# Attention over edge chunks: a maximum scan that adds its penalty after the maximum, one difference, two relus on ScalarE

**Profile.** The page is one execution under the profiler, slowest core; times in us unless marked ns, Lnnn a source line. Parts: engine busy times, 40 slices in busy tenths (PEclk is TensorE's granted clock), DMA queues, the critical chain, the costliest instruction groups (busy, mean ns, idle before and its releaser), DMA issues. The chain is left out here.

```text
span 5995.6 us, 56686 instructions
## 1 busy us (share of the span) xinstructions
PE 2904.4 (48%) x11892; PEld 1748.5 (29%) x11892; DVE 3956.9 (66%) x7151; ACT 1422.4 (24%) x3210; POOL 4457.6 (74%) x4025
## 2 busy tenths in 40 slices
PE   0777777777731111111157850001333344459998
PEld 0344444444421010110135540001111122234444
DVE  7899999999976555555547765554444232258886
ACT  1444444444420000000000000000111111125555
POOL 6777777777767888888767767776777677678882
PEclk9999999999999999999999999999999999999999
DMA  5322222222222222222211112222222222265552
GB/s 212 91 56 55 58 56 55 59 55 59 56 66 29 37 29 37 29 29 36 21 12 17 17 21 32 32 32 28 38 38 37 28 33 36 34 148 161 158 147 81
DMA packets 471728, 337.72 MB, mean 56 GB/s; under 512 B 319855, under 2 KB 426592, under 8 KB 471038
## 3 DMA queue, kind: packets, MB, share of 16 engines
q0 software_dynamic: 177360, 78.71, 13.2%
q1 hardware_dynamic: 240264, 235.20, 12.9%
q10 hardware_dynamic: 54054, 23.29, 1.4%
HBM read 190.56 MB, written 152.56 MB: 57 GB/s over the span
## 5 line engine op out<-in xcount | busy, mean ns | idle before, releaser
L646 PE MATMUL p_w<-att_ef,att_w 17*128 17x512 f32 x784 | 704.6, 1075 | 269.1 <-DVE att_mxv L759 246.3
L862 POOL DMA_INDIRECT l_nodes<-ms_total,ms_to x392 | 614.7, 1568 | 135.0 <-issue 121.9
L607 POOL DMA_INDIRECT att_nodes<-att_rows,att_end x392 | 530.1, 1352 | 130.9 <-issue 108.2
L893 PE MATMUL p_ms<-one_only,ms_same_before 128*128 128x49 bf16 x392 | 85.6, 218 | 1068.8 <-DVE ms_same_before L982 1068.8
L1667 POOL DMA_INDIRECT final_nodes<-fs_rows,end_f x392 | 415.5, 1060 | 140.8 <-issue 118.8
L1293 POOL DMA_INDIRECT g_rows<-t3b_rows,g_idx x392 | 416.1, 1061 | 136.1 <-issue 125.6
L589 POOL DMA_INDIRECT att_xsr<-x_and_h,att_xsi x392 | 410.3, 1047 | 143.2 <-issue 119.1
L847 POOL DMA_INDIRECT ms_a<-att_nodes,ms_idx x392 | 395.9, 1010 | 138.1 <-issue 104.5
L1293 POOL DMA_INDIRECT g_rows<-t3a_rows,g_idx x392 | 397.4, 1014 | 134.3 <-issue 124.6
L1293 POOL DMA_INDIRECT gf_rows<-t_rows,gf_idx x392 | 389.9, 995 | 133.6 <-issue 124.9
L1058 POOL DMA_INDIRECT el_rows<-l_nodes,el_idx x392 | 378.4, 965 | 138.8 <-issue 123.9
(11 more groups left out here) (338 smaller groups left out, 7826.4 us busy)
## 6 DMA issues: line engine op xcount, KB each, us to landing
final_nodes<-att_zeros SPq DMA_DIRECT2D x98, 512.0 KB, 2.7
ng_f<-final_nodes SPq DMA_DIRECT2D x56, 896.0 KB
ms_srow<-in_src_rows SPq DMA_DIRECT2D x28, 896.0 KB
x_and_h<-ft_row ACTq DMA_DIRECT2D x14, 896.0 KB
att_pen<-pen_row SPq DMA_DIRECT2D x98, 128.0 KB
t3c_rows<-g_row SPq DMA_DIRECT2D x28, 448.0 KB
fs_rows<-t3c_rows POOLq DMA_DIRECT2D x24, 448.0 KB, 5.6
ft_x<-in_x SPq DMA_DIRECT2D x14, 448.0 KB
```

What stands on the lines that cost most here:

```text
L607: nc.gpsimd.indirect_dma_start(out=d["a0"][:, :], out_offset=bass.IndirectOffsetOnAxis(ap=end_idx[:, k, t:t + 1], axis=0), in_=rows[:, k, ...
L646: mm = nc.tensor.matmul(p_w[u][:, q, :], weights[:, (2 * q + u) * P:(2 * q + u + 1) * P], ef[:, k, :], start=True, stop=True)
L862: nc.gpsimd.indirect_dma_start(out=d["a1"][:, :], out_offset=bass.IndirectOffsetOnAxis(ap=to_idx[:, g, t:t + 1], axis=0), in_=total[:, g, ...
```

**Starting point.**

- median of 3 runs: 6002.2 us (5999.04 to 6005.44)
- profiled execution, its time: 5997.35 us
- profiled execution, its span: 5995.6 us
- GpSimd (POOL) busy: 4457.6 us, 74%
- VectorE (DVE) busy: 3956.9 us, 66%
- TensorE (PE) busy: 2904.4 us, 48%
- ScalarE (ACT) busy: 1422.4 us, 24%
- granted TensorE clock, all 40 slices: 9 tenths or more

**Computes.**

```python
w_m = (efeat @ W_msg + b_msg).reshape(E, in_f, -1)
w_a = (efeat @ W_attn + b_attn).reshape(E, in_f, -1)
h_src = feat[src][:, :, None]
e1 = w_m * h_src
e2 = w_a * h_src
seg_max = jax.ops.segment_max(e2, dst, num_segments=N)
ex = jnp.exp(e2 - seg_max[dst])
denom = jax.ops.segment_sum(ex, dst, num_segments=N)
attn = ex / denom[dst]
ft = jax.ops.segment_sum(e1 * attn, dst, num_segments=N)
return ft.sum(axis=1)
```

**Patch.** The penalty stands at the last edge of a run and no longer at the first, and the scan takes the maximum before it adds the penalty, so that the scan's previous element is the old maximum with the penalty already in it. The two exponents, each the smaller of zero and plus or minus one difference, are formed by two relus on ScalarE (exp(-relu(-d)) and exp(-relu(d))) in place of two subtractions from the new maximum. ScalarE takes the exponentials of a chunk before it copies the source rows of the next. The row `pen` is read once per half, by the scan.

```diff
-            ts(pen[:], starts[:], PEN, None, ALU.mult).then_inc(pen_in, 1)
+            ts(pen[:], m["ends"][:], PEN, None, ALU.mult).then_inc(pen_in, 1)
...
             def exponentials(c, u):
-                act.wait_ge(args_in, 2 * c + u + 1)
-                nc.scalar.activation(ex[:, u], arg[:, u, 1], ACT.Exp).then_inc(exp_done, 1)
-                nc.scalar.activation(p_keep[u][:], arg[:, u, 0], ACT.Exp).then_inc(exp_done, 1)
+                act.wait_ge(diff_in, 2 * c + u + 1)
+                nc.scalar.activation(over_by[:, u, 0], diff[:, u], ACT.Relu, scale=-1.0).then_inc(over_in, 1)
+                nc.scalar.activation(over_by[:, u, 1], diff[:, u], ACT.Relu).then_inc(over_in, 1)
+                act.wait_ge(over_in, 4 * c + 2 * u + 1)
+                nc.scalar.activation(ex[:, u], over_by[:, u, 0], ACT.Exp, scale=-1.0).then_inc(exp_done, 1)
+                act.wait_ge(over_in, 4 * c + 2 * u + 2)
+                nc.scalar.activation(p_keep[u][:], over_by[:, u, 1], ACT.Exp, scale=-1.0).then_inc(exp_done, 1)
...
-                if at(1):
-                    place_sources(*at(1))
                 exponentials(c, 0)
                 exponentials(c, 1)
                 if at(1):
+                    place_sources(*at(1))
                     take_spread(*at(1), 0)
                     take_spread(*at(1), 1)
...
-                    tt(mxv[:, u, 1:3], p_w[u][:], hb[:, u:u + 1].to_broadcast([P, 2, W]), ALU.mult).then_inc(x_done, 1)
+                    tt(mxv[:, u], p_w[u][:], hb[:, u:u + 1].to_broadcast([P, 2, W]), ALU.mult).then_inc(x_done, 1)
...
-                    st.did(scan(now[u][:, 1:W + 1], pen[:, k], mxv[:, u, 1], was[u], ALU.add, ALU.max))
+                    scan(now[u][:, 1:W + 1], mxv[:, u, 0], pen[:, k], was[u], ALU.max, ALU.add).then_inc(top_in, 1)
                 st.wait()
-                st.did(tt(mxv[:, 0, 0], now[0][:, 0:W], pen[:, k], ALU.add))
-                tt(mxv[:, 1, 0], now[1][:, 0:W], pen[:, k], ALU.add).then_inc(pen_read, 1)
-                st.wait()
-                tt(arg[:, 0], mxv[:, 0, 0:2], now[0][:, 1:W + 1].rearrange("p (o x) -> p o x", o=1).to_broadcast([P, 2, W]),
-                   ALU.subtract).then_inc(args_in, 1)
-                v.wait_ge(pen_read, c + 1)
-                tt(arg[:, 1], mxv[:, 1, 0:2], now[1][:, 1:W + 1].rearrange("p (o x) -> p o x", o=1).to_broadcast([P, 2, W]),
-                   ALU.subtract).then_inc(args_in, 1)
+                for u in range(2):
+                    v.wait_ge(top_in, 2 * c + u + 1)
+                    tt(diff[:, u], mxv[:, u, 0], now[u][:, 0:W], ALU.subtract).then_inc(diff_in, 1)
```

More of the change, by code:

```diff
@@ L489, in attention @@
     hs, hb = sb("att_hs", [P, 2, C, D * D]), sb("att_hb", [P, 2, W])
-    mxv = sb("att_mxv", [P, 2, 3, W])
-    arg, ex = sb("att_arg", [P, 2, 2, W]), sb("att_ex", [P, 2, W])
+    mxv = sb("att_mxv", [P, 2, 2, W])
+    diff, over_by, ex = sb("att_diff", [P, 2, W]), sb("att_over", [P, 2, 2, W]), sb("att_ex", [P, 2, W])
     top = sb("att_top", [P, 2, 2, W + 1])
@@ L506, in attention @@
     consts, state_in, zeros_in, filled, own = one("consts", "state_in", "zeros_in", "filled", "own")
-    hs_in, hb_out, hb_in, w_out, x_done, pen_read = one("hs_in", "hb_out", "hb_in", "w_out", "x_done", "pen_read")
-    args_in, exp_done, part_in, den_in, log_in, inv_in = one("args_in", "exp_done", "part_in", "den_in", "log_in", "inv_in")
+    hs_in, hb_out, hb_in, w_out, x_done, top_in = one("hs_in", "hb_out", "hb_in", "w_out", "x_done", "top_in")
+    diff_in, over_in, exp_done, part_in, den_in, log_in, inv_in = one("diff_in", "over_in", "exp_done", "part_in", "den_in", "log_in", "inv_in")
     ratio_in, out_in, rows_in, endi_in = one("ratio_in", "out_in", "rows_in", "endi_in")
@@ L545, in loads @@
                 sp.dma_start(ef[:, k, :], io["ef_t"][:, cols(c * W, W)]).then_inc(ef_in[k], DMA)
-                since(sp, pen_read, c - 1)
+                since(sp, top_in, 2 * c - 2)
                 if not isinstance(c, int):
@@ L744, in _ @@
             for u in range(2):
-                nc.vector.memset(top[:, u, 1, W:W + 1], 0.0).then_inc(state_in, 1)
+                nc.vector.memset(top[:, u, 1, W:W + 1], PEN).then_inc(state_in, 1)
                 nc.vector.memset(den[:, u, 1, W - 1:W], 0.0).then_inc(state_in, 1)
@@ L777, in _ @@
                     v.wait_ge(exp_done, 4 * c + 2 * u + 1)
-                    tt(part[:, u], mxv[:, u, 2], ex[:, u], ALU.mult).then_inc(part_in, 1)
+                    tt(part[:, u], mxv[:, u, 1], ex[:, u], ALU.mult).then_inc(part_in, 1)
                     v.wait_ge(exp_done, 4 * c + 2 * u + 2)
@@ L1905, in _ @@
                     tt(agg0[:], a0[:], over(ndinv[:, tiles(c)], D), ALU.mult).then_inc(agg0_in, 1)
-STEPS_FT, STEPS_AT, STEPS_MS, STEPS_GF, STEPS_NB, STEPS_NG = 6, 14, 114, 14, 17, 40
+STEPS_FT, STEPS_AT, STEPS_MS, STEPS_GF, STEPS_NB, STEPS_NG = 6, 8, 114, 14, 17, 40
 INPUTS = ("x", "src_s", "dst_s", "next_s", "src_b", "dst_ext", "src_rows", "ef_t", "ea_t", "wgt", "w_att", "root_w",
```

**Effect.** About level: a run takes 0.21% more time than it did.

The changed kernel takes 6013.38 us (median of 20 runs, 6003.51 to 6021.37) against 6001.1 us before (20 runs, 5995.78 to 6005.44): 1.0021 times the time, 95% interval 1.0014 to 1.0028. It is slower by about 12 us. The profiled executions span 6016.4 and 5995.6 us; the granted clock of TensorE is 1.00 in the attention in both.

A forecast was written before the change was run, and what follows sets the result against it. VectorE was taken to pace the attention's 98 chunks at 15.9 us, with GpSimd's DMAs a second limit close behind. GpSimd's chunk falling to 15.0 us would save 0.9 x 98 = 88 us: 5914 us, range 5810 to 6002.

The forecast's parts named there:

- VectorE's saving: Attention, VectorE's chunk: two additions removed and two subtractions about halved, 2.4 us a chunk, 238 us in all.
- GpSimd as a second limit close behind VectorE: Attention: GpSimd's 11 indirect DMAs a chunk, issued one upon the other, limit it at or just below 15.9 us.
- That VectorE makes GpSimd's long DMAs long: Attention: VectorE's traffic stretches GpSimd's DMAs, the same scatter taking 0.99 us at one moment and 2.03 at another.
- The forecast's bound: Attention, GpSimd: all DMAs at 1.0 us would give 14.3 us a chunk, a gain of 157 us.
- I expect about half of the stretch to go: 15.0 us: Attention, GpSimd's chunk: about half the stretch by VectorE's traffic vanishes, leaving 15.0 us, a gain of 88 us.
- The slower way named in the forecast: Attention: source-row copies behind two more relus per half deliver the product's operand late; chunk 16.1 us, kernel 6020 us; slower 0.06.

**Why the prediction was right or wrong.**

The main cause: in the changed kernel GpSimd's indirect DMAs pace the attention, at 16.2 us a chunk, and VectorE stretches them. All 238 that started beside a VectorE instruction with two SBUF operands (300 to 1690 us) took 1.46 us or more in place of 0.97, and ended behind such an instruction's end; before the change 218 of 523 had slipped through. The new order of ScalarE makes the two engines meet at the same place in every chunk. With these operands read from PSUM instead (other values, the instructions' shapes unchanged) the changed kernel took 5814.86 us instead of 6013.38. With ScalarE's order alone put back it took 5882.61 us.

The Trainium skill's page "SBUF — State Buffer", section "Who interferes with whom", states that a VectorE instruction with two SBUF inputs contends with a GpSimd instruction that reads SBUF, and not with one that only writes it. The traces agree that such instructions and the indirect DMAs contend (after the change 238 of 238 long beside them and none of 704 elsewhere, before it 305 of 523 and none of 435). These DMAs take their row numbers from an SBUF tile; that it is this read that stands was not tested.

**VectorE's saving, forecast at 2.4 us a chunk: right, and it came to about 2.3.** VectorE's work fell from 389.0 us in 452 instructions of 18 a chunk to 329.65 us in 399 of 16: 15.5 to 13.2 us a chunk.

**GpSimd as a second limit close behind VectorE: right.** Before, VectorE paced: with its second operands read from PSUM the kernel before took 5996.56 us, 0.9992 times the time, although all long DMAs were gone. After, VectorE waited 3.0 us a chunk for an operand that hangs on GpSimd's gather.

**That VectorE makes GpSimd's long DMAs long: right.** In the changed kernel no DMA of 1.1 us or more was left from 400 to 1500 us without the two-SBUF operands, and GpSimd's chunk was 14.0 us. The forecast's bound, 14.3 us from DMAs of 1.0 us, was near.

**"I expect about half of the stretch to go: 15.0 us" is the step that failed.** The prediction put GpSimd's chunk of 15.9 us at 14.3 us of its own and 1.6 us of stretch by VectorE, and took it that, with less work on VectorE, half of the stretch would go, 88 us in all. It gave no reason for the half, and the stretch grew. Over a window of 300 to 1600 us, the time of the long DMAs beyond 0.965 us came to 2.0 us a chunk before and 2.3 after.

What counts is not only how long VectorE runs such instructions but where the DMAs start among them. Once GpSimd paces, VectorE's product waits for the gathered rows; so scans, differences, ratios and first part follow the last source gather at a nearly fixed distance (7.6 to 7.9 us), 5.5 us without a break. In the trace the fourth scatter and the first source gather behind it were stretched in all of 80 chunks, the second source gather in 60. The scatter's stretch even sets the place of the next meeting: it started 0.10 to 0.35 us into the first scan, yet ended 0.78 us behind that scan's end each time, so that the gather behind it began each time 0.09 us ahead of the second scan's end. In the 20 chunks in which the second gather was short, the first alone took some 3.35 us, and the chunk 17.2 us against 15.9 in the other 60. The sum agrees: eleven DMAs of 0.965 us with gaps of 0.305 us are 13.97 us; with 2.3 us of stretch that is 16.3, against 16.24 measured. With ScalarE's old order put back the stretch was 0.7 us, and the chunk 14.7.

**The slower way named in the forecast (copies of source rows behind the exponentials, a late operand, 6020 us): the size was met, the reason only in part, so that the size is luck.** The product did wait, 3.0 us a chunk. But ScalarE's copies had themselves waited for the gathered rows, 217.7 us in 80 chunks, so the two relus ahead of them did not make the operand late. With the order unchanged and the two-SBUF operands gone the kernel was 198.5 us faster; and the order alone, in the kernel before, gave 6002.76 us, 1.0004 times the time. The order costs through the place where the engines meet: putting it back gained 131 us with two-SBUF operands and 2.7 us without them, which is no more than runs of one kernel differ by (one run of each). The forecast gave this way 6%. It weighed the two halves of the change apart, and they do not add up: the arithmetic alone gains 1.8%, the order alone nothing, and both together lose 0.2%.

**What to carry to other kernels.**

Before taking work from one engine, look for the next whose instructions stand end to end, and ask what its durations are made of: one instruction that takes 0.97 us here and 1.9 there is waiting inside its own time, and no list of waits shows it. Line up its starts with the other engines' instructions; if one kind of neighbour explains the long ones, its place matters as much as its length. Where two engines hinder each other, time each half of a change apart and both together.

**What the runs showed of the hardware.**

An indirect DMA of GpSimd takes 0.94 to 1.01 us beside VectorE instructions with an operand in PSUM, and can be stretched to as much as 3.35 us beside those with two SBUF operands (scan and elementwise alike, 512 or 1024 elements a partition). Before the change all that started with 0.42 us or more of such a neighbour to come were long (305), but for 9 that started in its first 0.01 us; those with 0.14 us or less were short (209). After it, 86 with only 0.09 us to come were long all the same, beside the next instruction. Each of the 543 long ones ended 0.75 to 0.88 us after the end of one such instruction, so that it seems to do nearly all its work behind it; when several follow each other without a break, it can miss more than one. VectorE's instructions hardly change: a subtraction of 1024 took 1217 ns with two SBUF operands, and 1212 to 1213 with one of them in PSUM.

In the profile the stretch is GpSimd's busy time, between gaps of 0.30 us: the engine looks fully busy while it waits. Which of VectorE's instruction ends lets a DMA through, when several follow each other, was not settled.
